# Gated-delta attention chunks inside a ternary FFN: state product, output unit, score copies and one chunk's gates at other places in the order

## What was changed

It touches five things in the order of the work, and adds or removes no arithmetic. (1) The product of the state with F, `S x F(c, NL)`, moves from the stage `o` to the end of the stage `levels` of the same chunk. (2) In groups 1 and 2 the even chunk's `o` comes after unit 2 rather than 1, and with it `wo`, `state` and `oT` after unit 3 rather than 2. (3) The even chunk's score copies, which were four at unit 0 (two `masks` stages) and the rest at unit 1.5, stand at 1.5, 1.5, 2 and 2.5. (4) The first step of the chain of the next chunk waits for `levels_done` in place of `o_done`. (5) The gates of chunk 6 on DVE and POOL move from the end of group 0 to unit 6 of group 1.

```diff
--- before.py
+++ after.py
@@ -277,14 +277,14 @@
         POOL_NEXT_FAST = {"fetch": (0, 3), "norm2": (6, 11), "sums0": (7, None), "sums1": (7, None), "xlo": (7, None)}
         SP_NEXT_FAST = {"turn": (10, 12)}
 
-        PE_FAST = {"levels": (0, 5), "o": (1, 8), "wo": (2, 9)}
+        PE_FAST = {"levels": (0, 5), "o": (2, 8), "wo": (3, 9)}
         DVE_FAST = {"chain0": (-2, None), "chain1": (-2, None),
                     "chainA": (None, 2.5), "chainB": (None, 3), "chainC": (None, 3.5), "chainD": (None, 4),
-                    "chainE": (None, 4.5), "masks0": (0, 6.5), "masks1": (0, 7), "masks2": (1.5, 7.5),
-                    "masks3": (1.5, 8), "state": (2, 9), "resid0": (5, 10.5), "resid1": (5.5, 11),
+                    "chainE": (None, 4.5), "masks0": (1.5, 6.5), "masks1": (1.5, 7), "masks2": (2, 7.5),
+                    "masks3": (2.5, 8), "state": (3, 9), "resid0": (5, 10.5), "resid1": (5.5, 11),
                     "xlo": (DOWN, DOWN + 1), "xloS": (DOWN, DOWN + 1), "norm2a": (8.5, 11.5), "norm2b": (9, HT + 1),
                     "apply": (10, DOWN), "sums": (None, DOWN)}
-        ACT_FAST = {"gt": (0, 6), "oT": (2, 9), "xhiN": (HT, HT + 2), "xhiS": (HT + 1, HT + 2)}
+        ACT_FAST = {"gt": (0, 6), "oT": (3, 9), "xhiN": (HT, HT + 2), "xhiS": (HT + 1, HT + 2)}
         POOL_FAST = {"fetch": (-1, 0), "sums0": (10, None), "sums1": (11, None), "norm2": (9, HT + 1)}
         SP_FAST = {"turn": (HT, HT + 1)}
 
@@ -312,7 +312,8 @@
         R12_POOL, R3_POOL = (9, 10), range(2 * DT)
         EXPS_AT = {11: (4,), 12: (5,), 13: (6,)}
         T_AT = {4: (3,), 6: (2,), 8: (4,), HT + 2: (1,)}
-        GATES_AT = {12: (5,), 14: (6,)}
+        GATES_AT = {12: (5,)}
+        LATE_GATES = (1, 6)
         R3_CUT = (0, 5 * P, H)
 
         def tile(c, b):
@@ -737,7 +738,6 @@
             fetch(4)
             gates(5)
             fetch(5)
-            gates(6)
 
             for g in FAST:
                 for k in range(HT + 2):
@@ -746,6 +746,8 @@
                     for s, c in POOL_AT.get((g, k), ()):
                         if (s, c) != ("fetch", 5):
                             attn(s, c)
+                    if (g, k) == LATE_GATES:
+                        gates(6)
                     if 1 <= k <= HT:
                         hidden_b(g, k - 1)
                 for s, c in POOL_AT.get((g, UNITS - 1), ()):
@@ -1204,14 +1206,14 @@
                     dve.wait_ge(factors_ready, c + 1)
                     dve.wait_ge(stored, c + 1)
                     if c > 1:
-                        dve.wait_ge(o_done, c)
+                        dve.wait_ge(levels_done, c)
                     chain(c, range(0, 4))
                 if s == "chain1":
                     chain(c, range(4, NL))
                 if s == "chainA":
                     dve.wait_ge(factors_ready, c + 1)
                     dve.wait_ge(stored, c + 1)
-                    dve.wait_ge(o_done, c)
+                    dve.wait_ge(levels_done, c)
                     chain(c, (0,))
                 if s == "chainB":
                     chain(c, (1, 2))
@@ -1648,15 +1652,14 @@
                             for b in range(B):
                                 done = nc.tensor.matmul(gt_at[half(a), b, :], Gk(c, NL)[half(b), half(a)],
                                                         ident[half(b), half(b)], start=True, stop=True)
+                    if c > 0:
+                        for a in range(2):
+                            for b in range(B):
+                                done = nc.tensor.matmul(pco[b][half(a), 0:P], S[half(b), half(a)], F(c, NL)[half(b), :],
+                                                        start=True, stop=False)
                     done.then_inc(levels_done, 1)
                 if s == "o":
                     pe.wait_ge(scores_ready, c + 1)
-                    if c > 0:
-                        pe.wait_ge(state_ready, c)
-                        for a in range(2):
-                            for b in range(B):
-                                nc.tensor.matmul(pco[b][half(a), 0:P], S[half(b), half(a)], F(c, NL)[half(b), :],
-                                                 start=True, stop=False)
                     for b in range(B):
                         for a in range(2):
                             done = nc.tensor.matmul(pco[b][half(a), 0:P], kept(c, 4 + b, 5 + b)[:, half(a)],
```

## What the kernel has to compute

```python
def step(S, inp):                      # attention, per token; S is (batch, 64, 128)
    qt, kt, vt, bt, dt = inp           # bt = sigmoid(x Wb + bb), dt = softplus(x Wd + bd)
    kv = jnp.einsum('bk,bv->bkv', kt, vt)
    S = bt[:, :, None] * S + dt[:, :, None] * kv
    return S, jnp.einsum('bk,bkv->bv', qt, S)

x = x + attn(layernorm(x))             # attn ends in a product with Wo
h = layernorm(x)
hidden = sigmoid(h @ quant(w1).T) * (h @ quant(w2).T)   # quant: -1, 0 or 1
x = x + hidden @ quant(w3).T
```

## Baseline

| | before |
|---|---|
| time, median of 3 | 315.82 us (315.80 to 315.84) |
| the profiled execution's own time | 315.67 us |
| its span | 313.7 us |
| PE busy | 305.7 us, 97% |
| DVE busy | 253.6 us, 81% |
| ACT busy | 187.2 us, 60% |
| POOL busy | 181.8 us, 58% |
| granted TensorE clock | 1.0 of full speed throughout |

### Its profile

How to read it: one execution, slowest core, us unless ns; L and a number is a source line. 1 busy time by engine, 2 the same in 40 slices (tenths; PEclk the granted TensorE clock), 3 DMA queues, 4 the chain that set the end, 5 groups by cost and what they waited for, 6 DMA issues and landing times.

```text
span 313.7 us, 7357 instructions
## 1 busy us (share of the span) xinstructions
PE 305.7 (97%) x2604; PEld 217.6 (69%) x2604; DVE 253.6 (81%) x553; ACT 187.2 (60%) x416; POOL 181.8 (58%) x424
## 2 busy tenths in 40 slices
PE   7999999999999999979999999999999999999996
PEld 5989779864545444456887744778876448888885
DVE  6879899999979999996867879669677855459985
ACT  3687896888967462633666454347664405776450
POOL 7298335589990586997334897733477402655400
PEclk9999999999999999999999999999999999999999
DMA  7999900567783325710000039200000690000003
GB/s 191 371 390 393 404 32 2 78 123 115 122 120 67 69 33 120 151 68 0 3 3 1 2 62 206 102 2 2 3 2 0 95 240 36 3 2 0 3 0 134
DMA packets 55413, 29.43 MB, mean 94 GB/s; under 512 B 46801, under 2 KB 48337, under 8 KB 55377
## 3 DMA queue, kind: packets, MB, share of 16 engines
q1 hardware_dynamic: 55056, 28.97, 36.4%
q10 hardware_dynamic: 320, 0.00, 0.1%
HBM read 13.89 MB, written 4.19 MB: 58 GB/s over the span
## 4 chain that ended last, share of the span: by engine, by line
PE 66%; POOL 12%; DVE 12%; issue 4%; ACT 3%; DMA 2%; POOLq 0%; DVEq 0%; ACTq 0%
PE ffn L1870 21%; PE pd L1870 7%; PE pd L1785 6%; PE ffn L1785 6%; PE ffn L1587 6%; PE pd L1612 3%; PE lev L1678 3%; PE lev L1799 3%; POOL tot L615 2%; PE ffn L1575 2%; PE lev L1689 2%; DVE w_nat L1186 2%; DMA w12T<-q 2%; POOL tmk L619 2%; PE oc L1799 1%
## 5 line engine op out<-in xcount | busy, mean ns | idle before, releaser
L1870 PE MATMUL ffn<-w_nat,w12T 128*128 128x256 f16 x468 | 63.7, 273 | 2.1 <-DVE q L1436 2.0
L1870 PEld LDWEIGHTS ffn<-w_nat,w12T 128*128 128x128 f16 x468 | 44.7, 98 | 11.4 <-DVE q L1436 3.5
L694 POOL TENSOR_TENSOR xnT<-xnT,q 128x256 f32<-128x256 f32 x28 | 21.2, 758 | 40.7 <-DVE w_nat L1452 20.8
L1756 PE MATMUL ffn<-w_nat,w12T 128*128 128x512 f16 x176 | 39.3, 379 | 0.1
L1785 PE MATMUL ffn<-w3T,w_nat 128*128 128x512 f16 x176 | 38.6, 379 | 0.0
L1870 PE MATMUL ffn<-w_nat 128*128 128x256 f16 x216 | 32.4, 273 | 0.2 <-ACT w_nat L997 0.2
L1785 PEld LDWEIGHTS ffn<-w3T,w_nat 128*128 128x128 f16 x176 | 17.2, 98 | 20.7 <-issue 0.6
L1756 PEld LDWEIGHTS ffn<-w_nat,w12T 128*128 128x128 f16 x176 | 16.7, 98 | 20.7 <-issue 1.5
L1436 DVE SCALAR_TENSOR_TENSOR q<-ffn,w_nat 128x256 f32<-128x256 f32 x33 | 14.0, 423 | 16.9 <-PE ffn L1870 16.4
L1870 PE MATMUL pd<-w_nat 128*128 128x256 f16 x180 | 27.0, 273 | 0.0
L1587 PE MATMUL ffn<-xnT,w_proj 128*128 128x256 f32 x112 | 25.8, 384 | 0.4
(11 more groups left out here) (242 smaller groups left out, 717.0 us busy)
## 6 DMA issues: line engine op xcount, KB each, us to landing
x_sb<-in_L_attn_x_dram SPq DMA_DIRECT2D x16, 256.0 KB, 7.1
out_dram<-x_sb SPq DMA_DIRECT2D x15, 256.0 KB, 2.5
w_nat<-in_L_ffn_w_dram SPq DMA_DIRECT2D x2, 1536.0 KB, 12.9
w_nat<-in_L_ffn_w_dram SPq DMA_DIRECT2D x2, 1408.0 KB, 14.4
w_nat<-in_L_ffn_w_dram SPq DMA_DIRECT2D x2, 1280.0 KB, 13.6
w_proj<-in_L_attn_Wv_dram SPq DMA_DIRECT2D x1, 256.0 KB, 5.0
wo<-in_L_attn_Wo_dram SPq DMA_DIRECT2D x1, 256.0 KB, 13.7
out_dram<-x_sb SPq DMA_DIRECT2D x2, 128.0 KB, 1.7
```

Of the source, the lines that this page charges most:

```text
L694: nc.gpsimd.tensor_tensor(hid_f32(g, u)[:, HP:2 * HP], sig[:, u % 2, HP:2 * HP], up[:, u % 2, HP:2 * HP], ALU.mult).then_inc(pool_hid, 1)
L1756: done = nc.tensor.matmul(bank[n % 3][:, :], w12T[:, a * DT + t, u * P:(u + 1) * P], xT(g)[:, part, t, :], start=t == 0 and part == 0, sto ...
L1870: done = nc.tensor.matmul(out[:, 0:HP], weights[:, t, u * P:(u + 1) * P], tokens[:, part, t, :], start=first and t == 0 and part == 0, sto ...
```

## On the chip

Run time went down by 0.84%.

| | before | after |
|---|---|---|
| time, median | 315.83 us | 313.21 us (312.91 to 313.55) |
| ratio to before | | 0.9916, interval 0.9899 to 0.9933 |
| span of the profiled execution | 313.7 us | 311.1 us |
| PE busy | 305.7 us | 304.6 us |

The kernel is faster by 2.6 us. The forecast was 1.4 us, with 313.8 us as its lower bound: the direction was right, the size was not.

The account below looks back on a forecast made before the run. The prediction took PE to bound the kernel, busy for 305.7 of 313.7 us. Its terms summed as 315.8 - 1.95 + 0.5 + 0.1 = 314.4 us, with a range of 313.8 to 315.3 us.

Parts of the forecast that it names:

- The start of group 1: Start of group 1: PE's waits of 1.65 us for `up_b` and 0.30 us for the last score copy go, 1.95 us.
- what is given back: Group 1: new PE waits of 0.5 us at unit 2 and 0.1 us at unit 6, set against the gain.
- one queue, VectorE's: Start of group 1: chunk 6's gates and four score copies on DVE delay `up_b`; PE waits 1.65 us.
- ScalarE held back at unit 2: Group 1, unit 2: POOL's products behind the fetch of chunk 5 can still hold ScalarE back, 0.5 us of PE wait.
- 0.1 us at unit 6: Group 1, unit 6: 3.25 us of gates on POOL meet 2.85 us idle, lengthened by 0.4; 0.1 us lost.
- The state product's place: State product, moved from `o` to `levels`: costs PE the same in its new place.
- The other side: Group 1, unit 6: longer gates hold hidden products, ScalarE and PE about 3 us, giving 316.8 us; chance of slower 0.06.

## Looking back

### Why the prediction was right in direction and too small in size

**The start of group 1.** The forecast said: PE waits 1.65 us there for `up_b` because VectorE does the gates of chunk 6 and four score copies first, and 0.30 us for the last copy; both go, 1.95 us. Both went, and the mechanism on VectorE is there: with the copies left in front of `up_b` and only the gates moved, a wait of 0.43 us stays. But the term was too small. By PE's start times the waits of this place cost 2.53 us (1.81, 0.37 and 0.35), and the stretch from `levels` of chunk 4 to `levels` of chunk 5 went from 22.63 to 20.10 us, which is 2.53 of the 2.6 us gained. (That the two agree to the last digit is chance: the stretch also holds 0.16 us that the state product saves and 0.23 us of new waits.) So the step that failed is this term, 1.95 us for what was 2.53. Two things were missed. The forecast summed the idle times written on the rows, and these leave out the modelled tail of the matmuls before them: a row of four matmuls says 0.60 us, while the next four start 0.44 us after it. And the third wait, marked 0.18 us, was left out. The forecast's sum was 1.95 less 0.6 us, and 2.6 us were measured: of the 1.2 us missing, this term is 0.6, the price put on what is given back another 0.3 (0.6 for 0.30 us), and the rest is the net of smaller terms, the state product's among them.

**What bounds there.** The forecast named one queue, VectorE's; there were two. The gates of chunk 6 also stood on GpSimd in front of the first hidden products of the group, and through these, ScalarE's conversion and the copy behind it in ScalarE's order, they held the last product of unit 2. In the kernel before this shows as only 0.35 us, because VectorE's queue had already made PE late; the rest of it was hidden. With the gates put back on both engines and everything else as changed, the kernel took 317.8 us, 0.44% more than the kernel before, with a single PE wait of 3.06 us at the end of that chain and a lower clock behind it. With them put back on VectorE alone it took 313.52 us. The forecast had priced GpSimd only as something to be given back.

**The main cause.** The move of chunk 6's gates out of the start of group 1 is what makes the change pay. By itself, on both engines, it took the kernel of before from 316.11 to 314.74 us (ratio 0.9951), and the stretch from 22.63 to 21.05 us. Seen from the changed kernel its GpSimd part is by far the larger: put back, it costs 4.5 us of the stretch (1.6 of them by the lower clock), the VectorE part 0.4 us. Moving the GpSimd part alone in the kernel before was not tried; there VectorE's queue would still have stood before `product3`. The other 0.95 us of the stretch (21.05 to 20.10) comes from the later copies and output together with the state product's place, and only once the gates are out of the way: without the gates' move these same edits made the kernel slower than before (317.8 us). How the 0.95 us divides among them was not tried by itself; the two waits that the gates' move left, 0.59 us at `product3` and about 0.4 us at the state product, are of its size.

A part of the gain may be one that no single trace shows. In 5 of 20 executions of the kernel before the mean granted clock was 0.995, and these took 316.97 to 317.56 us, against a median of 315.93 us of the other fifteen; so it was in 4 of 10 with only the state product moved and in 3 of 5 with the gates put back. Of the 18 executions of the three kernels in which GpSimd does the gates late none was under 0.999. Where the clock fell in the kernel before is not on record.

**What was to be given back.** The forecast set 0.5 us for ScalarE held back at unit 2, and 0.1 us at unit 6. At unit 2 the product came 0.07 us late (143.24 us against 142.30 + 0.87), since the fetch of chunk 5 left GpSimd at 140.83 us and the chain of two products, conversion and copy just fitted. At unit 6 the gates took 3.7 us with the gap to the next product, in the idle stretch that was there, and PE lost 0.07 us (`product7` of unit 7 at 162.90 against 161.96 + 0.87); with the gates' move alone it lost 0.17 us there. A small new wait of 0.16 us came one unit later (the eight matmuls at 146.34 take 1.03 us to the next instead of 0.87): the state's update and a chain step now stand before `up_b` of unit 2. It comes again in group 2 (the eight matmuls at 207.83 take 1.02 us), where it uses up what the state product saves.

**The state product's place.** The forecast said that it costs PE the same in either place. In the trace it does not: from the first matmul of a stage to the FFN's next one, `levels` grew from 1.20 to 1.42 us and `o` shrank from 1.19 to 0.81 us, 0.16 us less for a chunk. The Trainium skill, "TensorEngine Tiling (Array Packing)", Key Properties, says that a change of tiling mode drains the array; the product of 64x64 tiles now follows other 64x64 ones instead of standing between matmuls of 128x128 and of 128x64 tiles, and by that rule, the traces agree in sign. Yet the move alone left the time where it was (316.07 beside 316.11 us, with an interval of 0.16% either way). In group 1 the waits of before swallow it, and in the front of the kernel it costs: `levels` of chunk 1 ends 0.3 us later for ScalarE, whose queue has no slack there, `oT` comes at 44.93 instead of 44.65 us, and PE waits 0.45 us before `wo`. The stretch from `levels` of chunk 1 to that of chunk 2 is 0.22 or 0.23 us longer than before in each of the four kernels with the product moved. That is about the 0.27 us that the changed kernel is behind when group 1 begins, though three kernels with the same front differ by as much in when they reach group 1 (`levels` of chunk 4 at 135.63 to 135.92 us).

**The other side.** The forecast's way to a slower kernel, GpSimd's gates too long at unit 6, came about only in its first half: the gates took 3.68 us there against 3.25 us, their last operation 0.89 us against 0.46, but the products behind them were hardly late. The place where GpSimd's gates do hold PE for 3 us is the one they were moved from.

### What to carry to other kernels

Where one stage sits on several engines, ask of each engine what stands behind it there, and follow every one of them to the busy engine: a wait that the profile puts down to one queue can hide nearly all of a second. Measure what a wait costs by the start times of the instructions on both sides of it, against the spacing where nothing waits, and not by the idle time on its row. A move whose effect is nil or bad by itself can be worth a microsecond behind another one, so undo the parts of a change one at a time from the changed kernel, too. What a part is worth then holds for that order only.

### What the runs showed of the hardware

A PE wait of 3.06 us cost more than its length: the granted clock was 0.50 (1.2 GHz) between 148 and 150 us, after PE had stood still from 143.7 to 146.8 us, and the work behind it took 4.29 instead of 2.67 us. In two of five executions of that kernel the mean clock stayed at 1.00. The wait of 1.65 us in the kernel before left the clock at 1.00 in the profiled execution; in 5 of 20 others the mean was 0.995, and no trace says after what.

The eight fp32 matmuls of the state product (64x64 tiles) cost 0.22 us behind other 64x64 ones and 0.38 us between matmuls of 128x128 and of 128x64 tiles.
